# The first norm's fp16 result turned by DMA transposes instead of TensorE transposes

**Trace summary.** One profiled execution on the slowest core, in us unless ns is written; L12 is line 12 of the kernel. 1 busy time (PEld: TensorE's weight loads), 2 busy tenths in 40 slices (PEclk: granted clock), 3 DMA queues, 4 the chain that ended last, 5 costly groups with the idle time before them and its releaser, 6 DMA issues.

```text
span 1199.2 us, 16633 instructions; the slowest of 8 cores (1195.3 to 1199.2 us)
## 1 busy us (share of the span) xinstructions
PE 1163.9 (97%) x5876; PEld 547.5 (46%) x5876; DVE 639.4 (53%) x939; ACT 247.0 (21%) x403; POOL 94.7 (8%) x173
## 2 busy tenths in 40 slices
PE   4999999899989999999999999999999999999997
PEld 1444445565444444444444444444444444444443
DVE  0153335655776855565575553455454657743545
ACT  0100101333444422222222222222221000000001
POOL 4010000000000000000000000000023101011000
PEclk8999999999999999999999999999999999999998
DMA  9999999875869955756584664456479915496634
GB/s 132 161 207 258 300 196 249 268 203 127 163 189 250 172 93 87 124 97 99 86 135 78 102 105 75 71 99 103 80 105 140 132 28 81 93 193 153 147 125 176
DMA packets 42992, 170.38 MB, mean 142 GB/s; under 512 B 4512, under 2 KB 5536, under 8 KB 30624
## 3 DMA queue, kind: packets, MB, share of 16 engines
q0 software_dynamic: 27920, 100.67, 52.3%
q1 hardware_dynamic: 14576, 67.30, 16.6%
q10 hardware_dynamic: 416, 1.34, 0.3%
HBM read 253.19 MB, written 16.78 MB: 225 GB/s over the span
## 4 chain that ended last, share of the span: by engine, by line
PE 95%; DMA 2%; DVE 1%; issue 1%; ACT 0%; POOL 0%; DVEq 0%; ACTq 0%; POOLq 0%
PE pb L638 41%; PE pb L728 13%; PE pb L719 11%; PE pb L321 6%; PE pb L317 5%; PE pb L559 3%; PE pb L337 2%; PE pb L413 2%; PE pb L481 2%; PE pb L530 2%; PE pb L349 2%; DMA xch<-xT 2%; PE pb L392 1%; PE pb L377 1%; PE pb L418 1%
## 5 line engine op out<-in xcount | busy, mean ns | idle before, releaser
L638 PE MATMUL pb<-x1T,gq 128*128 128x512 f16 x864 | 192.7, 379 | 0.0
L638 PE MATMUL pb<-tsum,ssum 128*128 128x512 f16 x704 | 159.1, 379 | 0.0
L728 PE MATMUL pb<-dT,h 128*128 128x512 bf16 (+2 forms) x732 | 152.2, 371 | 0.0
L638 PEld LDWEIGHTS pb<-x1T,gq 128*128 128x128 bf16 x864 | 84.5, 98 | 102.0
L728 PEld LDWEIGHTS pb<-dT,h 128*128 128x128 bf16 x732 | 71.2, 98 | 81.1
L638 PEld LDWEIGHTS pb<-tsum,ssum 128*128 128x128 bf16 x704 | 68.9, 98 | 83.1
L966 DVE TENSOR_TENSOR partg<-pb,partg 128x512 f32<-128x512 f32 x60 | 41.4, 691 | 109.3 <-PE pb L638 107.7
L1505 ACT ACTIVATE partg<-partg,gsc 128x512 f32<-128x512 f32 x66 | 47.6, 721 | 166.5 <-DVE partg L966 166.5
L638 PE MATMUL pb<-tsum,gq 128*128 128x512 f16 x352 | 79.6, 379 | 0.0
L638 PE MATMUL pb<-x1T,ssum 128*128 128x512 f16 x352 | 79.6, 379 | 0.0
L321 PE MATMUL pb<-wv,xch 128*128 128x512 bf16 x320 | 70.4, 379 | 0.0
(11 more groups left out here) (164 smaller groups left out, 1288.3 us busy)
## 6 DMA issues: line engine op xcount, KB each, us to landing
gq<-gud POOLq DMA_DIRECT2D x44, 1024.0 KB, 13.0
stg<-wqd SPq DMA_DIRECT2D x16, 1024.0 KB, 22.3
stg<-prd SPq DMA_DIRECT2D x16, 1024.0 KB, 11.3
xch<-xT POOLq DMA_DIRECT2D x30, 512.0 KB, 20.8
w<-dnd POOLq DMA_DIRECT2D x44, 256.0 KB, 8.4
dT<-dnd POOLq DMA_DIRECT2D x22, 512.0 KB, 7.5
y<-xq SPq DMA_DIRECT2D x8, 1024.0 KB, 8.7
x1fd<-y SPq DMA_DIRECT2D x8, 1024.0 KB, 7.1
```

Of the source, the lines that this page charges most:

```text
L638: mm = pe.matmul(bank[b][:], lhs[:, k * 128:(k + 1) * 128], rhs(k), start=(start and k == 0), stop=(k == 7), skip_group_check=not start)
L728: return pe.matmul(bank[b][:, 0:hi - lo], row[inner(pos), tt // 4][:, (tt % 4) * 128:(tt % 4 + 1) * 128], dT[s % 8][:, pos % 4, lo:hi], st ...
```

**Starting point.**

- time, median of 3 (lowest to highest): 1200.77 us (1200.14 to 1201.04)
- the profiled execution: time, span: 1200.77 us, 1199.2 us
- TensorE matmul busy: 1163.9 us, 97%
- VectorE busy: 639.4 us, 53%
- ScalarE busy: 247.0 us, 21%
- DMA read and written in HBM: 253.19 MB, 16.78 MB

**Task.**

```
Q = x @ WQ.T + bQ;  K, V = x @ WK.T + bK, x @ WV.T + bV      (512 wide, repeated 4 times)
attn = softmax(causal(Q @ K.T)) / sqrt(128)
x1 = layernorm(x + (attn @ V) @ proj)
h = silu((x1 @ gate_w.T) * gate_s) * ((x1 @ up_w.T) * up_s)  (5632 wide)
out = layernorm(x1 + (h @ down_w.T) * down_s)
```

**Modification.**

`turn_x1` is gone from TensorE, VectorE and ScalarE. ScalarE issues, behind its fp16 copy of a tile, one DMA transpose from `x1b` to the tile's columns of `x1T`, 512 KB from SBUF to SBUF. TensorE waits for four of them ahead of the first gate/up product; VectorE waits for them ahead of its sums; the next copy into `x1b` waits for the previous tile's transpose. The fp16 identity and its semaphore go too.

```diff
...
@@ -461,8 +459,7 @@
                                stop=(ct == CT - 1))
             mm.then_inc(ptread, 1)
 
-        def values(i, ahead, hooks=None):
-            hooks = hooks or {}
+        def values(i, ahead):
             cs = value_chunks(i)
             for m in range(len(cs) + 2):
                 if ahead <= m < len(cs):
@@ -481,8 +478,6 @@
                         mm = pe.matmul(bank[Z_BANK][:], pt[PT_N[i, c] % 4][:, j, :], vv[c][:, j, :],
                                        start=(m == 2 and j == 0), stop=(m == len(cs) + 1 and j == 3))
                     mm.then_inc(ptread, 1)
-                if m in hooks:
-                    hooks[m]()
 
         def turn_z(i):
             nonlocal nt
@@ -531,20 +526,6 @@
                                start=(d == 0), stop=(d == 3))
             mm.then_inc(full[b], 1)
 
-        def turn_x1(i):
-            nonlocal nt
-            if i == order[0]:
-                pe.wait_ge(idh_done, 1)
-            pe.wait_ge(x1b_done, place[i] + 1)
-            for h in range(2):
-                b = T_BANKS[nt % len(T_BANKS)]
-                nt += 1
-                pe.wait_ge(free[b], claim(("tx", i, h), b))
-                for d in range(8):
-                    mm = pe.transpose(bankh[b][:, d * 128:(d + 1) * 128],
-                                      x1b[:, (h * 8 + d) * 128:(h * 8 + d + 1) * 128], idh[:])
-                mm.then_inc(full[b], 1)
-
         def ahead(n, h):
             if h == 0:
                 pe.wait_ge(d_gu[n % 4], 16 * (n // 4 + 1))
@@ -552,9 +533,7 @@
                 b = 2 * (n % 2) + w
                 pe.wait_ge(free[b], claim(("gu"[w], n) if h else ("p", n, w), b))
                 if n == 0 and h == w == 0:
-                    for i in range(4):
-                        for x in range(2):
-                            pe.wait_ge(*free_of(("tx", i, x)))
+                    pe.wait_ge(d_x1T, 16 * 4)
                 for ct in range(8 * h, 8 * h + 8):
                     mm = pe.matmul(bank[b][:], gu[n % 4][:, w, ct, :], x1T[0][:, ct, :], start=(ct == 0),
                                    stop=(ct % 8 == 7), skip_group_check=(h == 1))
@@ -605,14 +584,10 @@
             for c in value_chunks(i)[:2]:
                 turn_p(i, c)
             project(lo, 3, S_BANKS[(ns + 1) % 3])
-            if prev is None:
-                values(i, 2)
-            else:
-                values(i, 2, {i - 2: lambda lo=lo: turn_x1(lo + 1)})
+            values(i, 2)
             prev = i
         project(7, 0, 0)
         project(7, 1, 1)
-        turn_x1(0)
         project(7, 2, 7)
         project(7, 3, 6)
         turn_z(4)
@@ -624,11 +599,9 @@
             ahead(n, 0)
             project(i, 2, 7)
             project(i, 3, 6)
-            turn_x1(i + 1)
             ahead(n, 1)
         ahead(4, 0)
         ahead(4, 1)
-        turn_x1(4)
         ahead(5, 0)
         ahead(5, 1)
@@ -914,12 +887,6 @@
             ve.tensor_scalar(out=y[:], in0=y[:], scalar1=mv[:, h, 0:1], scalar2=rstd[:, h:h + 1],
                              op0=OP.subtract, op1=OP.mult).then_inc(norm_done, 1)
 
-        def turn_x1(i):
-            b = at["tx", i, 1][0]
-            ve.wait_ge(*full_of(("tx", i, 1)))
-            ve.tensor_copy(x1T[i // 4][:, 8:16, (i % 4) * 128:(i % 4 + 1) * 128],
-                           bankh[b].rearrange("p (d t) -> p d t", d=8)).then_inc(free[b], 1)
-
         def sum_x1(lo, hi):
             nonlocal t_n
             cols = slice((lo - 4) * 128, (hi - 4) * 128)
@@ -928,10 +895,7 @@
                 return x1T[tch][:, 8 * kh:8 * kh + 8, cols].rearrange("p (g k) t -> p g k t", g=2)
 
             t1, t2, t4 = (tsum[:, g:g + 2, 0, :, cols] for g in (2, 0, 4))
-            for i in range(lo, hi):
-                for h in range(2):
-                    ve.wait_ge(*free_of(("tx", i, h)))
-                    ve.wait_ge(*free_of(("tx", i - 4, h)))
+            ve.wait_ge(d_x1T, 16 * (place[lo] + 1))
             ve.tensor_sub(t1, x1(1, 0), x1(0, 0)).then_inc(t_done, 1)
             t_n += 1
             ve.wait_ge(t_done, t_n)
@@ -1135,8 +1099,6 @@
         ve.tensor_copy(bkh[:, :, 0], bkc[:]).then_inc(bkh_done, 1)
         ve.wait_ge(bkh_done, 1)
         ve.tensor_sub(bkh[:, :, 1], bkc[:], bkh[:, :, 0]).then_inc(bkh_done, 1)
-        ve.wait_ge(d_c["idb"], 16)
-        ve.tensor_copy(idh[:], idb[:]).then_inc(idh_done, 1)
         evac_v(6, 0)
         fold(21)
         scores(3)
@@ -1188,13 +1150,11 @@
                     ve.tensor_copy(pxT[:, 4 * kx:4 * kx + 4, :].rearrange("p d t -> p (d t)"),
                                    bank[b][:]).then_inc(free[b], 1)
             else:
-                turn_x1(lo + 1)
                 norm(lo)
             evac_z(i)
             prev = i
         project(7, 0)
         project(7, 1)
-        turn_x1(0)
         project(7, 2)
         project(7, 3)
         stats(7, (0, 1, 2, 3))
@@ -1372,15 +1330,11 @@
             if place[i] == 0:
                 se.wait_ge(ptread, z_read(NT - 1))
             else:
-                se.wait_ge(*full_of(("tx", order[place[i] - 1], 1)))
+                se.wait_ge(d_x1T, 16 * place[i])
             se.activation(out=x1b[:], in_=y1[buf1[place[i]]][:], func=AF.Copy).then_inc(x1b_done, 1)
-
-        def turn_x1(i):
-            b = at["tx", i, 0][0]
-            se.wait_ge(*full_of(("tx", i, 0)))
-            se.activation(out=x1T[i // 4][:, 0:8, (i % 4) * 128:(i % 4 + 1) * 128],
-                          in_=bankh[b].rearrange("p (d t) -> p d t", d=8),
-                          func=AF.Copy).then_inc(free[b], 1)
+            se.wait_ge(x1b_done, place[i] + 1)
+            se.dma_start_transpose(out=x1T[i // 4][:, :, (i % 4) * 128:(i % 4 + 1) * 128],
+                                   in_=x1b[:]).then_inc(d_x1T, 16)
 
         def keep(n):
             for w in range(2):
@@ -1458,8 +1412,6 @@
                     turn_p(i, cs[m])
                 if prev is None and m == i - 1:
                     norm_a(3)
-                if prev is not None and m == i - 2:
-                    turn_x1(lo + 1)
                 if prev is not None and m == i:
                     norm_a(lo)
             if prev is None:
```

More of the change, by code:

```diff
@@ L157, in build_program @@
     idb = small("idb", [128], BF16, 2)
-    idh = sb("idh", [128], F16, 205.25)
     mx = small("mx", [2, 8])
@@ L174, in build_program @@
     bankb = [b[:].bitcast(BF16) for b in bank]
-    bankh = [b[:].bitcast(F16) for b in bank]
     def sem(name):
@@ L205, in build_program @@
         "tw_done", "sw_done", "group_done", "b1_done", "ca_done", "join_done", "mul_done"))
-    idh_done, t_done, s_done, sil_done, h_done, e_done = (sem(nm) for nm in (
-        "idh_done", "t_done", "s_done", "sil_done", "h_done", "e_done"))
+    d_x1T, t_done, s_done, sil_done, h_done, e_done = (sem(nm) for nm in (
+        "d_x1T", "t_done", "s_done", "sil_done", "h_done", "e_done"))
     c_done, k_done = sem("c_done"), sem("k_done")
```

**Effect.** Change in run time: +3.4%.

The changed kernel takes 1241.34 us (median of 4, 1240.63 to 1241.62) beside 1200.77 us for the kernel before: a ratio of 1.0338, 95% interval 1.0318 to 1.0358. It is 40.6 us slower, where 3.8 us faster was forecast. Some executions on these chips are disturbed and take longer; the times compared here are those of the others, and where only one such time is left, that is said.

The account below looks back on a forecast made before the run. TensorE, busy 97% of the span, was taken to set the pace where the change acts. The terms -5.4 - 3.6 + 4.6 + 0.6 gave -3.8 us, so 1197.0 us, range 1191 to 1207.

Parts of the forecast that it names:

- Transposes and evacuations removed: TensorE in three value passes and the four tiles after: no transposes or evacuation waits, gaining 5.4 us and 3.6 us.
- The first gate/up product would wait for tile 0: Before the first gate/up product: the 3.4 us from tile 0's copy becomes an 8 us transpose latency, adding 4.6 us.
- "ScalarE issues" the transposes: On ScalarE: it issues eight DMA transposes of 512 KB in place of TensorE's 128 transposes; no time given for issuing.
- Contention with the loads of gu: From 357 us on: gu loads, 15.9 us each to land, share DMA engines with the transposes; 0.6 us allowed.
- Later tiles have room: After tile 0: sums needing tile 4 are first read some 19 us after its copy, and TensorE has its projections.
- The strongest way to the other side: Before the first gate/up product: transposes of 18 us or more hold TensorE, delay gu loads; near 1206 us; slower 0.33.

**Why the prediction was wrong.**

The main cause of the 40.6 us: a DMA transpose occupies the engine that issues it, and beside GpSimd's loads of weights it can occupy it for long. ScalarE was held for 21.2, 8.0 and 9.1 us by three of its eight issues; its exp and its PSUM evacuations came late, and TensorE stood still 16.6 and 17.4 us for them, 34.0 of 43.6 us of new waits. With the loads held back until the second transpose had landed, that issue fell to 3.3 us and the next grew to 25.3 us. With SyncE issuing the same transposes, the median core fell from 1235.3 to 1208.2 us. Behind this cause stands a second that nearly hides its removal: the tiles land late beside the loads. With SyncE as the issuer the slowest core still set 1226.5 to 1237.7 us, beside 1239.7 us: on the two slowest cores of one execution the last tile landed 40.8 and 42.6 us after its issue, and TensorE waited 28.7 and 33.0 us behind it.

Step by step, as the prediction put it:

- Transposes and evacuations removed give about 9 us (5.4 us in three value passes, 3.6 us in the four tiles behind). Right in kind and in size: seven tiles of 0.89 us, without tile 0, and 3.1 us of waits for evacuations make 9.3 us.
- The first gate/up product would wait for tile 0, whose transpose lands after about 8 us. The mechanism was right and the size too small: it landed after 10.3 us, the distance from the copy's end to the product grew by 7.1 us instead of 4.6 us, and TensorE idled 9.6 us. The lower clock behind it, 0.61, which made sixteen matmuls last 5.93 us instead of 3.45 us, was not in the sum.
- "ScalarE issues" the transposes: the issue itself had no price in the sum. This is the step that failed. It asked when the data would arrive, and never how long the issuer would be busy, nor who waits for that issuer: 34.0 us, and 1.7 + 2.5 + 3.0 = 7.2 us of lower clock behind those three stops.
- Contention with the loads of gu was allowed 0.6 us, from a median of 15.9 us to landing and from 357 us on. The reading was wrong in place and size: four of the six loads were issued together at 304 us (the row below), and the slowest of the six took 34.0 us to land, so they stood beside the transpose of tile 2. It took 25.2 us to land, and a plain copy of the same data in the same places, with issues of 0.6 us, still left the kernel at 1238.7 us.
- Later tiles have room, some 19 us from the copy of tile 4 to the first use of its sums. In the changed kernel it landed after 11.6 us and nobody waited for it; with SyncE as the issuer it took 42.6 us on the slowest core, and the room was not enough.
- The strongest way to the other side named a slow transpose of 18 us or more and an end near 1206 us. Part of the mechanism was there, but at tile 0 it counted only the product's wait; the hold at tiles 2, 6 and 4, with the rest, made a loss of 40.6 us instead of the 5 us it named.

The trace before the change had a part of the warning. GpSimd's issue of four loads, and two stretches (busy times, PEclk, DMA share, GB/s):

```profile
304.16 2.80 POOL L1578 DMA_DIRECT2D gu<-gud  x4 [40.12 <-PE pb L425]
...
316.00:340.00 24.00, 23.08 (x142) 11.58 (x141) 19.03 (x43) 11.16 (x16) 0.00 (x0) 1.00 1.02 217
...
357.00:413.00 56.00, 55.88 (x311) 27.31 (x309) 41.20 (x68) 28.11 (x41) 3.01 (x5) 1.00 0.95 214
```

The DMA engines were busy with a share of 1.02 and of 0.95 where six of the eight transposes were to go, and all eight were to be issued by ScalarE, for whose exp and evacuations TensorE waits. It could not show how long an issue takes.

The Trainium skill, DMA: Bandwidth & Descriptors, Issuing engines are not separate DMA queues, says that DMAs of ScalarE, SyncE and GpSimd end on the same 16 engines and interleave. The runs agree: with SyncE as the issuer the transposes still took up to 42.6 us to land beside loads from GpSimd. The same section calls the time to issue a DMA usually small beside the DMA itself; the plain copy agrees (0.6 us against 9.5 us to land), the transpose beside loads does not (21.2 us of 25.2 us).

**What to carry to other kernels.**

Price a DMA transpose three times: the time it lands, the time its issuer is held, and what the issuer's other work is worth to the engine at the limit; put it on an engine with nothing else to do, and look at what else fills the DMA engines at that moment. The first alone is not enough: here SyncE as the issuer gave back 27.1 us on the median core, but the slowest core set 1226.5 to 1237.7 us, beside 1239.7 us. Replacing 0.9 us of TensorE work a tile by such a transfer can pay only where the transfer can be late without anyone waiting: here `x1b` had one buffer and the first gate/up product followed the last of four tiles by 3.4 us. Moving one such transfer out of a busy stretch moves the others too, so all have to be checked again.

**What the runs showed of the hardware.**

- The issue of a 512 KB SBUF-to-SBUF transpose took 1.5 us at the least and mostly 3.2 us of ScalarE with no load of GpSimd under way, and 21.2 us beside four loads of 1 MB. Two of the long issues ended within 0.2 us of the landing of a load (408.69 and 408.89 us, 439.29 and 439.24 us). A plain copy of the same bytes, in pieces of 256 bytes, took 0.6 us to issue beside the same loads.
- Away from the loads the transpose was no slower than that copy: the quickest landings were 4.4 us (with SyncE as the issuer) and 4.1 us for the copy. The Trainium skill, Advanced Engine Details and Errata, X-Bar Transpose (TRN2), says that transposes are as fast as regular DMAs; these two minima agree with it.
- Beside GpSimd's loads, the small packets of another queue were spread thin: 0.52 MB of transposes had 12.5% of the engines' time from 317 to 342 us, against 64.5% from 414 to 419 us without them. Both are about 3.2 us of all 16 engines.
